# Attention block with a sparse mask: layer-norm rows spread by TensorE, and ScalarE's side work placed in even units

## The chip, the cores and the metric

The kernel runs on the 8 cores of one Trainium2 chip. Each core computes 512 of the 4096 target rows and reads all 4096 source rows; the cores do not talk to each other. The metric is the device time of the slowest core in microseconds. The engines are called by the names of the profile: PE (matrix products), ACT (ScalarE), DVE (VectorE), POOL (GpSimd) and SP, whose queue issues every load.

## The reference, cut to what matters

```python
hs, ht = layer_norm(x, scale, bias), layer_norm(h_target, scale, bias)
q = (ht @ Wq + bq) / sqrt(64);  k = hs @ Wk + bk;  v = hs @ Wv + bv     # 8 heads of 64
logits = where(adj != 0, q @ k.T, -1e30)                                # 4096 x 4096 a head
h = ht + softmax(logits) @ v @ Wo + bo
h = layer_norm(h, scale2, bias2)
out = layernorm(x + h + gelu(h @ W1) @ W2)
```

The data are float32. The kernel keeps that precision by splitting each operand into a high part, rounded by ACT, and the rest, formed by DVE or POOL, and by three products for each (high by high, low by high, high by low).

## The kernel before, in words

**Work.** The source rows are cut into 8 chunks of 512. A chunk is a period p; its 16 units are 4 pairs of heads times 4 tiles of 128 source rows. In this text unit 0 to 15 is the place inside a period (`at` in the code). For each unit PE forms the scores (line 2218, 6 matmuls into the only pair of score banks `s_ps`), ACT takes the exponential (line 1735), DVE multiplies by the edge mask (1913) and adds to the running sums (1932), and PE multiplies the result with v (2229).

**PE's order.** PE works in pairs of units: scores of an even unit u, then half of a fill, which is 24 matmuls (2173) of the projection of the next chunk's k and v, then the scores of u+1, then the two products with v of the units u-2 and u-1. The scores of a unit wait until the exponential of the unit before has read the banks. A fill is finished in units 2, 6, 10 and 14, and ACT then evacuates its two results (`take`, lines 1669 and 1675), DVE the low half of k (1890).

**Side work of ACT.** In between the exponentials ACT also makes the high parts of the next chunk's transposed x (`x_hi`, 1609, into `f_zt`), the two passes over an edge block of 128x1024 (`adj_sizes`, 1692, absolute value, and `edges`, 1699, sign), the high parts of the chunk's mean and standard deviation (`cols_hi`, 1621 and 1622) and the copy of the rank rows (`rank_rows`, 1649). All of it stands behind the exponential of its unit, and behind the evacuations of that unit.

**The order of loads.** SP issues in the order of the code and waits in place. In period p it loads x of chunk p+2, then does `columns_to_rows(p+2)`: it waits for the four columns of statistics of chunk p+2 (`x_cols`, whose low parts DVE writes in lines 1850 and 1851), writes them to memory (1444), reads them back turned into rows, element by element (1451), waits for that, and copies the rows to three more places (1455). Behind it come two tiles of `xt`, then the second edge block of chunk p+1 (`load_adj(p + 1, 1)`, line 1432), two more tiles, and the first edge block of chunk p+2. There is one buffer for edge blocks: each load waits until `edges` has read the one before.

**The head.** Before period 0 the 512 target rows are normalized, transposed, split and multiplied with Wq. The scale and the bias of the norm are loaded to all 128 partitions by a broadcasting load (1435); DVE needs them in lines 1809 and 1816.

Of the kernel before, what the change touches and what calls it, by code (L numbers as in the profile page):

```python
# [1249 lines left out]
def fast(nc, io, scr, mem):  # L1250
# [23 lines left out]
    scale1, bias1, bo_b, scale2, bias2 = (mem["rows"][:, i] for i in range(5))  # L1274
# [3 lines left out]
    bk_row = mem["rows"][0:1, 4]  # L1278
    bk_at = edge[0:1, 1].rearrange("p j t -> p (j t)").bitcast(F32)[:, 0:P]
# [109 lines left out]
    def x_tiles(u, ahead=0):  # L1389

        u += ahead
# [16 lines left out]
    def rank_due(u):  # L1408

        p, at = u // UNITS, u % UNITS  # L1410
        return [1] if u == 7 else [p + 1] if 0 < p < NC - 1 and at == 1 else []

    def sync(sp):
# [28 lines left out]
        def columns_to_rows(c):  # L1442
            sp.wait_ge(x_cols_ok, 2 * c)
            sp.dma_start(scr_cols[c % 2], x_cols[:].rearrange("p r q -> p (r q)").bitcast(F32)).then_inc(rank_dma, 16)
            if c == 1:
                sp.wait_ge(ident_ok, 7)
# [12 lines left out]
        load_rows("ln1_scale", 0, ln1_in)  # L1459
        load_rows("ln1_bias", 1, ln1_in)  # L1460
# [8 lines left out]
        sp.wait_ge(ident_ok, 6)  # L1469
# [66 lines left out]
    def gpsimd(pool):  # L1536
# [4 lines left out]
                           pattern=[[-1, P]], channel_multiplier=1).then_inc(ident_ok, 1)  # L1541
        pool.memset(ones[:], 1.0).then_inc(ident_ok, 1)
        pool.memset(rank_cols, 0.0).then_inc(ident_ok, 1)
        pool.memset(bk_at, 0.0).then_inc(ident_ok, 1)
        pool.wait_ge(ident_ok, 6)
# [47 lines left out]
    def scalar(act):  # L1593
# [30 lines left out]
        def first_cols_hi():  # L1624

            act.wait_ge(x_std_ok, 1)
            act.wait_ge(ident_ok, 8)
            for r, column in ((0, x_mv[:, :, 0:1]), (2, x_std[:].unsqueeze(2))):
                act.activation(x_pad[:, :, :, r].bitcast(F32R), column.broadcast_to([P, QT, 4]), ACT.Copy,
                               scale=(-1.0 if r == 0 else 1.0)).then_inc(x_cols_hi_ok, 1)  # L1630

        def first_rank_rows():

            act.wait_ge(pad_ok, 1)
# [66 lines left out]
        for half in range(2):  # L1701
            weights_hi("Q", half)
        for q in range(QT):
            take(("TQ", q))
        rank_cols_hi()
        take(("Q", 0))
        for k in range(KT):
            x_hi(0, k)
# [83 lines left out]
    def vector(dve):  # L1792
# [199 lines left out]
        moments_of_x(1, 0)  # L1992
        take(("K", 0, 0))
        weights_lo(dve, "V", 1)
        moments_of_x(1, 1)
        for u, (p, m, j) in enumerate(units):
# [21 lines left out]
            for c in moments_done(u - 2):  # L2018
# [81 lines left out]
    def tensor(pe):  # L2100
# [105 lines left out]

        def scores(u):
# [66 lines left out]
        pe.wait_ge(ident_ok, 4)  # L2274
        for q in range(QT):
# [183 lines left out]
```

## Time and profile before

| | |
|---|---|
| median of 3 runs | 641.69 us (640.81 to 641.87) |
| profiled execution, its own time | 638.16 us |
| its span on the slowest core (core 5) | 636.2 us |
| spans of the 8 cores | 629.4 to 636.2 us |
| busy: PE, DVE, ACT, POOL | 89%, 73%, 48%, 11% of the span |
| granted clock of core 5, mean | 0.970 |

PE's busy share counts overlapping matmuls, so it is not a measure of how well the array is used. The periods 1 to 5 run from 133.51 us to 401.71 us by the exponentials of their unit 0; period 6 starts at 401.71 us. What follows the periods is the output projection and the feed-forward layer.

### The profile page before, as it was taken

How to read it: one execution, taken by the hardware profiler on the slowest of the kernel's cores; microseconds unless marked ns; L12 is line 12 of the kernel's file. 1: busy time of each engine (PE TensorE's matmuls, PEld its weight loads, DVE VectorE, ACT ScalarE, POOL GpSimd, SP SyncE). 2: the span in 40 equal slices, each digit the busy share in tenths (PEclk: the TensorE clock that was granted, in tenths of full speed). 3: DMA queues.
4: the chain of work that ended last, by engine and by line, in shares of the span. 5: the costliest groups of instructions: out<-in, count | busy, mean ns of one | idle time of the engine just before them, and what ended most of it. 6: DMA issues, size and time to landing. Idle time of an engine off the chain costs nothing.

```text
span 636.2 us, 9294 instructions; the slowest of 8 cores (629.4 to 636.2 us)
## 1 busy us (share of the span) xinstructions
PE 566.8 (89%) x3539; PEld 371.6 (58%) x3539; DVE 465.1 (73%) x553; ACT 306.3 (48%) x391; POOL 71.9 (11%) x57
## 2 busy tenths in 40 slices
PE   1787989899999999899999989999889996999992
PEld 0554646565665666556656656576534445888871
DVE  5854786788988989889888988887878637434344
ACT  2364454546555665645565466555445532433320
POOL 3320001001001000100100100000000032444421
PEclk9998899999999999999999999999978897999997
DMA  8830254141412141131132112012392020000001
GB/s 230 278 106 16 68 90 128 3 125 42 84 53 67 3 134 47 22 102 51 50 57 79 35 2 66 2 31 70 106 339 85 1 66 2 1 1 1 1 1 70
DMA packets 36073, 43.19 MB, mean 68 GB/s; under 512 B 17377, under 2 KB 17377, under 8 KB 36022
## 3 DMA queue, kind: packets, MB, share of 16 engines
q1 hardware_dynamic: 36022, 42.53, 24.5%
q8 instruction: 30, 0.49, 0.3%
q14 instruction: 21, 0.17, 0.1%
HBM read 41.24 MB, written 1.11 MB: 67 GB/s over the span
## 4 chain that ended last, share of the span: by engine, by line
PE 69%; DVE 10%; ACT 8%; DMA 6%; issue 4%; SPq 1%; ACTq 0%; POOLq 0%; POOL 0%; DVEq 0%
PE f_w_ps L2173 21%; PE f_acc_ps L2229 13%; PE f_s_ps L2218 13%; PE f_acc_ps L2335 7%; ACT f_prob L1735 4%; PE f_acc_ps L2345 3%; PE f_s_ps L2345 3%; DVE f_prob L1913 3%; PE f_w_ps L2155 3%; DMA f_z<-in_x 2%; DMA f_adj<-in_adj_t 2%; DVE f_sums L1932 2%; DMA f_rows<-scr_cols 1%; PE f_w_ps L2243 1%; PE f_acc_ps L2194 1%
## 5 line engine op out<-in xcount | busy, mean ns | idle before, releaser
L1913 DVE TENSOR_TENSOR f_prob<-f_prob,f_edge 128x1024 f32<-128x1024 f32 x128 | 156.4, 1222 | 64.9 <-ACT f_prob L1735 53.6
L1735 ACT ACTIVATE f_prob<-f_s_ps,f_top,f_x_scale 128x1024 f32<-128x1024 f32 x114 | 137.5, 1206 | 96.0 <-PE f_s_ps L2218 81.1
L2173 PE MATMUL f_w_ps<-f_wkv,f_zt 64*128 64x512 f32 x768 | 182.0, 391 | 0.1
L2173 PE MATMUL f_w_ps<-f_zt,f_wkv 64*128 64x512 f32 x720 | 176.0, 391 | 1.9 <-DVE f_kst L1890 1.9
L1932 DVE TENSOR_TENSOR f_sums<-f_sums,f_prob 128x1024 f32<-128x1024 f32 x120 | 147.0, 1225 | 4.2
L2173 PEld LDWEIGHTS f_w_ps<-f_zt,f_wkv 64*128 64x128 f32 x720 | 133.4, 186 | 19.0 <-DVE f_kst L1890 2.3
L2218 PE MATMUL f_s_ps<-f_q,f_kst 64*128 64x512 f32 x768 | 120.3, 415 | 26.8 <-ACT f_prob L1735 19.0
L2173 PEld LDWEIGHTS f_w_ps<-f_wkv,f_zt 64*128 64x128 f32 x768 | 137.8, 186 | 8.9 <-PE f_w_ps L2173 0.5
L2229 PE MATMUL f_acc_ps<-f_prob,f_v 128*64 128x512 f32 x512 | 130.3, 632 | 0.0
L2218 PEld LDWEIGHTS f_s_ps<-f_q,f_kst 64*128 64x128 f32 x768 | 69.3, 186 | 91.1 <-ACT f_prob L1735 40.0
L2229 PEld LDWEIGHTS f_acc_ps<-f_prob,f_v 128*64 128x64 f32 x512 | 32.3, 141 | 62.7 <-issue 54.8
L2063 DVE TENSOR_TENSOR f_hg<-f_prob,f_hg 128x512 fp32r<-128x512 f32 x16 | 28.1, 1759 | 47.0 <-ACT f_hg L1788 47.0
L1578 POOL TENSOR_TENSOR f_w<-f_w_raw,f_w 128x1024 fp32r<-128x1024 f32 x16 | 38.3, 2393 | 189.9 <-ACT f_w L1768 189.9
L2335 PE MATMUL f_acc_ps<-f_hg,f_w 128*128 128x512 f32 (+1 forms) x216 | 48.8, 381 | 3.8 <-DVE f_hg L1886 3.8
L1558 POOL TENSOR_TENSOR f_x_rstd<-f_x_var,f_minus_half 128x4 f32<-128x4 f32 x8 | 13.7, 1708 | 311.7 <-DVE f_x_var L1840 311.7
L2335 PEld LDWEIGHTS f_acc_ps<-f_hg,f_w 128*128 128x128 f32 x216 | 39.5, 204 | 10.8 <-DVE f_hg L1886 4.3
L1669 ACT CAST f_kst<-f_w_ps 128x512 fp32r<-128x512 f32 x32 | 18.8, 587 | 50.0 <-PE f_w_ps L2146 50.0
L1768 ACT CAST f_w<-f_w_raw 128x1024 fp32r<-128x1024 f32 x16 | 16.7, 1048 | 42.8 <-PE f_s_ps L2345 41.6
L1739 ACT ACTIVATE f_prob<-f_s_ps,f_top,f_x_scale 128x512 f32<-128x512 f32 x28 | 20.3, 773 | 21.5 <-PE f_s_ps L2218 21.5
L2345 PE MATMUL f_acc_ps<-f_w,f_hg 128*128 128x512 f32 x96 | 24.5, 392 | 0.5 <-DVE f_hg L2063 0.5
L1890 DVE TENSOR_TENSOR f_kst<-f_w_ps,f_kst 128x512 fp32r<-128x512 f32 x32 | 21.9, 685 | 4.1 <-ACT f_kst L1669 4.0
L1675 ACT ACTIVATE f_v<-f_w_ps,f_x_rstd 128x512 f32<-128x512 f32 x32 | 22.1, 692 | 4.3 <-PE f_w_ps L2146 4.3
(125 smaller groups left out, 462.6 us busy)
## 6 DMA issues: line engine op xcount, KB each, us to landing
f_xt<-in_xt SPq DMA_DIRECT2D x32, 256.0 KB, 3.4
f_adj<-in_adj_t SPq DMA_DIRECT2D x16, 512.0 KB, 4.2
f_w_raw<-in_w SPq DMA_DIRECT2D x4, 2048.0 KB, 16.5
f_z<-in_x SPq DMA_DIRECT2D x28, 256.0 KB, 2.7
f_ht<-in_h_target SPq DMA_DIRECT2D x4, 256.0 KB, 7.0
f_sums<-in_Wq SPq DMA_DIRECT2D x2, 512.0 KB, 9.0
f_v<-in_x SPq DMA_DIRECT2D x1, 1024.0 KB, 11.7
f_sums<-in_Wk SPq DMA_DIRECT2D x2, 512.0 KB, 14.1
```

The lines of the kernel that those rows point to most:

```text
L1578: pool.tensor_tensor(w12[:, f % WR, 1], raw(f), w12[:, f % WR, 0].bitcast(F32), ALU.subtract).then_inc(f_lo_ok, 1)
L1675: act.activation(v_sb[:, c % 2, q], result, ACT.Copy, scale=x_rstd[:, c % 3, q:q + 1]).then_inc(act_took, 1)
L1735: act.activation(prob[:, u % PR], s_ps[:], ACT.Exp, bias=top[:, 3, m:m + 1], scale=scale).then_inc(exp_ok, 2)
L1890: dve.tensor_tensor(kst[:, m, 1], result, kst[:, m, 0].bitcast(F32), ALU.subtract).then_inc(dve_took, 1)
L1913: dve.tensor_tensor(prob[:, u % PR], prob[:, u % PR], edge[:, p % 2, j].unsqueeze(1).broadcast_to([P, 2, T]), ALU.mult).then_inc(prob_ok, 1)
L1932: dve.tensor_tensor(sums[:, m], first, prob[:, u % PR], ALU.add).then_inc(added, 1)
L2063: dve.tensor_tensor(g_lo[:, f % GR], g32[:, f % 2], g_hi[:, f % GR].bitcast(F32), ALU.subtract).then_inc(g_lo_ok, 1)
L2173: last = pe.matmul(task_bank(task), x, y, start=((part, k, i) == (0, 0, 0)), stop=False)
L2218: last = pe.matmul(s_ps[:, h], kst[rows, m, b, j * P:(j + 1) * P], q[rows, m], start=(i == 0), stop=(i == 2))
L2229: last = pe.matmul(acc_ps[rows, m], v_sb[:, p % 2, j, m * P + h * HD:m * P + (h + 1) * HD], prob[:, u % PR, h], start=((p, j) == (0, 0)), ...
L2335: last = pe.matmul(up_bank(f)[:, targets], w12[:, f % WR, b, cols], h2t[a][:, k, targets], start=(k == 0 and i == 0), stop=(k == KT - 1 an ...
L2345: last = pe.matmul(attn_bank(q), g[:, f % GR, cols], w12[:, f % WR, b, D:], start=(f == 0 and i == 0), stop=(f == FT - 1 and i == 2))
```

## The change

The change has four parts.

1. The scale and the bias of the first norm are loaded as one row each to partition 0. PE spreads them over the 128 partitions by a product with a row of ones, into the two score banks, and DVE reads them there. POOL sets the row of ones; counts of `ident_ok` and `pad_ok` move by one.
2. In the periods ACT's side work stands in even units only, behind the exponential and ahead of the evacuations. The edge passes of chunk p+1 move from units 5, 7, 11 and 13 to 0, 4, 8 and 12 (in period 0 to 4, 6, 8 and 14), `x_hi` from 4, 6, 8, 10 to 2, 6, 8, 10, the statistics from unit 4 to unit 6, and `rank_rows` from unit 1 to unit 0. DVE's `cols_lo` moves from unit 5 to unit 6.
3. The head of ACT and DVE is reordered: Wq's high parts between the transposes, `x_hi(0, ...)` around the first q, both edge passes of chunk 0 ahead of unit 0, V's weights ahead of the first k. PE does `rank_sums(1)` ahead of the scores of unit 0.
4. SP loads the first edge block ahead of Wv and the second ahead of `xt` of chunk 1. Its order inside the periods stays.

```diff
-    scale1, bias1, bo_b, scale2, bias2 = (mem["rows"][:, i] for i in range(5))
+    bo_b, scale2, bias2 = (mem["rows"][:, i] for i in range(2, 5))
+    scale1, bias1 = (mem["s_ps"][:, i] for i in range(2))
+    ones_row = mem["rows"][0:1, 3, 0:P]
...
-    def x_tiles(u, ahead=0):
+    def x_tiles(u):
         p, at = u // UNITS, u % UNITS
         if p == 0:
-            return [(1, at)] if at < QT else [(2, at - 10)] if 10 <= at < 10 + QT else []
-        return [(p + 2, (at - 4) // 2)] if p + 2 < NC and 4 <= at < 12 and at % 2 == 0 else []
+            return {0: [(1, 0), (1, 1)], 2: [(1, 2), (1, 3)], 10: [(2, 0), (2, 1)], 12: [(2, 2), (2, 3)]}.get(at, [])
+        return [(p + 2, (2, 6, 8, 10).index(at))] if p + 2 < NC and at in (2, 6, 8, 10) else []
+
+    def edge_steps(u):
+        p, at = u // UNITS, u % UNITS
+        steps = {4: (0, 0), 6: (0, 1), 8: (1, 0), 14: (1, 1)} if p == 0 else {0: (0, 0), 4: (0, 1), 8: (1, 0), 12: (1, 1)}
+        return [steps[at]] if p < LAST and at in steps else []
...
-        return [1] if u == 7 else [p + 1] if 0 < p < NC - 1 and at == 1 else []
+        return [1] if u == 7 else [p + 1] if 0 < p < NC - 1 and at == 0 else []
...
-        load_rows("ln1_scale", 0, ln1_in)
-        load_rows("ln1_bias", 1, ln1_in)
+        for i, name in enumerate(("ln1_scale", "ln1_bias")):
+            sp.dma_start(mem["rows"][0:1, i], io[name].unsqueeze(0)).then_inc(ln1_in, 16)
...
+        load_adj(0, 0)
         load_w(2)
-        load_adj(0, 0)
...
+        load_adj(0, 1)
         for k in range(KT):
             load_xt(1, k)
-        load_adj(0, 1)
...
         rank_hi_rows(0)
-        adj_sizes(0, 0)
-        edges(0, 0)
         weights_hi("V", 0)
+        weights_hi("V", 1)
         take(("K", 0, 0))
-        weights_hi("V", 1)
+        adj_sizes(0, 1)
+        edges(0, 1)
         rank_hi_rows(1)
...
+            for c in rank_due(u):
+                rank_rows(c)
+            for c in moments_done(u - 3):
+                scale_of_x(c)
+                cols_hi(c)
+            for i, step in edge_steps(u):
+                (adj_sizes if step == 0 else edges)(p + 1, i)
+            for c, k in x_tiles(u):
+                x_hi(c, k)
             for task in done_tasks(u):
                 take(task)
-            if p < LAST:
-                at = u % UNITS
-                if at in (5, 11):
-                    adj_sizes(p + 1, at // 6)
-                if at in (7, 13):
-                    edges(p + 1, at // 8)
-            for c, q in x_tiles(u):
-                x_hi(c, q)
-            for c in moments_done(u - 1):
-                scale_of_x(c)
-                cols_hi(c)
-            for c in rank_due(u):
-                rank_rows(c)
...
-            for c in moments_done(u - 2):
+            for c in moments_done(u - 3):
                 cols_lo(c)
...
+        def spread_rows():
+            pe.wait_ge(ln1_in, 16 * 2)
+            for i, row in enumerate((scale1, bias1)):
+                last = pe.matmul(row, ones_row, mem["rows"][0:1, i], start=True, stop=True)
+            last.then_inc(pad_ok, 1)
...
         project(("K", 0, 0))
+        rank_sums(1)
         for u in range(0, len(units), 2):
             scores(u)
-            if u == 0:
-                rank_sums(1)
```

The order of ACT's instructions in a period, before: units 4 to 7 of period 1 (`f_prob` is the exponential, `f_zt` x_hi, `f_adj` and `f_edge` the two edge passes, `f_x_cols` the statistics, `f_kst` and `f_v` the evacuations).

```order
L1609 ACTIVATE f_zt<-f_xt,f_cols 128x512
L1614 ACTIVATE f_x_scale<-f_x_rstd 128x4
L1621 ACTIVATE f_x_cols<-f_x_mv 128x4
L1622 CAST f_x_cols<-f_x_std 128x4
L1735 ACTIVATE f_prob<-f_s_ps,f_top,f_x_scale 128x1024
L1692 ACTIVATE f_adj<-f_adj 128x1024
L1735 ACTIVATE f_prob<-f_s_ps,f_top,f_x_scale 128x1024
L1669 CAST f_kst<-f_w_ps 128x512
L1675 ACTIVATE f_v<-f_w_ps,f_x_rstd 128x512
L1609 ACTIVATE f_zt<-f_xt,f_cols 128x512
L1735 ACTIVATE f_prob<-f_s_ps,f_top,f_x_scale 128x1024
L1699 ACTIVATE f_edge<-f_adj 128x1024
```

The statistics stood ahead of the exponential of unit 5 and the first edge pass behind it. The same engine before, units 9 to 13 of period 1:

```order
L1735 ACTIVATE f_prob<-f_s_ps,f_top,f_x_scale 128x1024 x2
L1669 CAST f_kst<-f_w_ps 128x512
L1675 ACTIVATE f_v<-f_w_ps,f_x_rstd 128x512
L1609 ACTIVATE f_zt<-f_xt,f_cols 128x512
L1735 ACTIVATE f_prob<-f_s_ps,f_top,f_x_scale 128x1024
L1692 ACTIVATE f_adj<-f_adj 128x1024
L1735 ACTIVATE f_prob<-f_s_ps,f_top,f_x_scale 128x1024 x2
L1699 ACTIVATE f_edge<-f_adj 128x1024
```

The second edge block's first pass (`f_adj`) stood behind the exponential of unit 11. The same engine now, from the exponential of unit 5 to that of unit 10 of period 1:

```order
L1749 ACTIVATE f_prob<-f_s_ps,f_top,f_x_scale 128x1024 x2
L1622 ACTIVATE f_x_scale<-f_x_rstd 128x4
L1629 ACTIVATE f_x_cols<-f_x_mv 128x4
L1630 CAST f_x_cols<-f_x_std 128x4
L1617 ACTIVATE f_zt<-f_xt,f_cols 128x512
L1677 CAST f_kst<-f_w_ps 128x512
L1683 ACTIVATE f_v<-f_w_ps,f_x_rstd 128x512
L1749 ACTIVATE f_prob<-f_s_ps,f_top,f_x_scale 128x1024 x2
L1700 ACTIVATE f_adj<-f_adj 128x1024
L1617 ACTIVATE f_zt<-f_xt,f_cols 128x512
L1749 ACTIVATE f_prob<-f_s_ps,f_top,f_x_scale 128x1024 x2
```

The statistics now stand behind the exponential of unit 6, and two units later, behind that of unit 8, comes the first pass of the second edge block.

SP's queue in the same period (now; before it stood the same, with other line numbers), from the statistics of chunk 3 on:

```order
L1451 DMA scr_cols<-f_x_cols 128x16
L1458 DMA f_rows<-scr_cols 4x512x1
L1462 DMA f_rows<-f_rows 4x512 x3
L1434 DMA f_xt<-in_xt 128x512 x2
L1439 DMA f_adj<-in_adj_t 128x2x512
L1434 DMA f_xt<-in_xt 128x512 x2
L1439 DMA f_adj<-in_adj_t 128x2x512
```

Here nothing moved: the second edge block of chunk 2 (the first `f_adj`) is issued behind the write and the two reads of the statistics of chunk 3.

## Rows read from the trace of the kernel before

**Rows 1.** The page, part 4: shares of the chain that ended last, by engine.

```profile
PE 69%; DVE 10%; ACT 8%; DMA 6%; issue 4%; SPq 1%; ACTq 0%; POOLq 0%; POOL 0%; DVEq 0%
```

**Rows 2.** Stretches, periods 1 to 5 (133.51 to 401.71 us): their sum and mean.

```profile
sum 268.20, PE 254.27 PEld 162.86 DVE 236.56 ACT 153.54 POOL 9.61; mean PE 50.85 PEld 32.57 DVE 47.31 ACT 30.71 POOL 1.92
```

**Rows 3.** Chain in order of time, stretch without a stall: start, us, what.

```profile
184.79 1.87 PE f_acc_ps L2229 x8
...
197.42 1.87 PE f_acc_ps L2229 x8
```

**Rows 4.** ACT, period 4: start, us, instruction, [idle before <- releaser].

```profile
315.30 1.21 ACT L1735 ACTIVATE f_prob<-f_s_ps,f_top,f_x_scale 128x1024 f32<-128x1024 f32 x1 [0.22 <-PE f_s_ps L2218]
...
319.24 0.72 ACT L1609 ACTIVATE f_zt<-f_xt,f_cols 128x512 fp32r<-128x512 f32 x1
...
335.99 1.06 ACT L1692 ACTIVATE f_adj<-f_adj 128x1024 f32<-128x1024 int32 x1 [1.70 <-DMA f_adj<-in_adj_t]
```

**Rows 5.** PE, same stretch.

```profile
314.18 0.96 PE L2218 MATMUL f_s_ps<-f_q,f_kst 64*128 64x512 f32 x6 [1.39 <-ACT f_prob L1735]
...
321.20 0.96 PE L2218 MATMUL f_s_ps<-f_q,f_kst 64*128 64x512 f32 x6 [0.55 <-ACT f_prob L1735]
```

**Rows 6.** DVE, same stretch.

```profile
317.44 1.22 DVE L1913 TENSOR_TENSOR f_prob<-f_prob,f_edge 128x1024 f32<-128x1024 f32 x1
318.70 1.22 DVE L1932 TENSOR_TENSOR f_sums<-f_sums,f_prob 128x1024 f32<-128x1024 f32 x1
319.84 0.68 DVE L1890 TENSOR_TENSOR f_kst<-f_w_ps,f_kst 128x512 fp32r<-128x512 f32 x1
```

**Rows 7.** SP's queue, same stretch.

```profile
317.55 0.33 SPq L1444 DMA_DIRECT2D scr_cols<-f_x_cols  x1
319.04 0.65 SPq L1451 DMA_DIRECT2D f_rows<-scr_cols  x1
328.11 1.85 SPq L1455 DMA_DIRECT2D f_rows<-f_rows  x3
...
330.99 0.43 SPq L1432 DMA_DIRECT2D f_adj<-in_adj_t  x1
```

**Rows 8.** DMA issues of 328 to 333 us: us to landing last.

```profile
f_adj<-in_adj_t SPq DMA_DIRECT2D x1, 512.0 KB, 5.0
```

**Rows 9.** Who waited for whom, 130 to 430 us: us, times, longest.

```profile
ACT f_adj L1692 <- DMA f_adj<-in_adj_t: 7.6, 4, 2.4
```

**Rows 10.** PE, 39 to 66 us.

```profile
39.37 1.07 PE L2197 MATMUL f_acc_ps<-f_rows,f_edge 1*64 1x512 f32 x2
...
64.58 1.26 PE L2218 MATMUL f_s_ps<-f_q,f_kst 64*128 64x512 f32 x6 [4.38 <-ACT f_prob L1735]
```

**Rows 11.** Stretches after PE's idle: us, PE busy, clock, DMA share, GB/s.

```profile
64.00:66.00 2.00, 1.42 (x8) 0.77 0.88 298
66.00:68.00 2.00, 2.00 (x12) 0.50 0.59 224
```

**Rows 12.** ACT: exponentials of units 8 and 12, period 0, and unit 1, period 1.

```profile
96.83 1.21 ACT L1735 ACTIVATE f_prob<-f_s_ps,f_top,f_x_scale 128x1024 f32<-128x1024 f32 x1 [5.16 <-DVE f_top L1906]
...
117.81 1.21 ACT L1735 ACTIVATE f_prob<-f_s_ps,f_top,f_x_scale 128x1024 f32<-128x1024 f32 x1 [4.60 <-DVE f_top L1906]
...
136.96 1.20 ACT L1735 ACTIVATE f_prob<-f_s_ps,f_top,f_x_scale 128x1024 f32<-128x1024 f32 x1 [2.23 <-PE f_s_ps L2218]
```

**Rows 13.** SP's queue, 95 to 130 us.

```profile
95.43 2.31 SPq L1432 DMA_DIRECT2D f_adj<-in_adj_t  x1
...
114.61 0.33 SPq L1444 DMA_DIRECT2D scr_cols<-f_x_cols  x1
...
129.93 0.43 SPq L1432 DMA_DIRECT2D f_adj<-in_adj_t  x1
```

**Rows 14.** DMA issues of 94 to 102 us.

```profile
f_adj<-in_adj_t SPq DMA_DIRECT2D x1, 512.0 KB, 8.9
```

**Rows 15.** DVE in the head.

```profile
8.32 0.75 DVE L1809 SCALAR_TENSOR_TENSOR f_ht<-f_ht,f_mv,f_rows 128x512 f32<-128x512 f32 x1 [3.55 <-DMA f_rows<-in_ln_bias]
```

More of the change, by code:

```diff
@@ L1445, in columns_to_rows @@
             if c == 1:
-                sp.wait_ge(ident_ok, 7)
+                sp.wait_ge(ident_ok, 8)
             else:
@@ L1468, in sync @@
         load_w(1)
-        sp.wait_ge(ident_ok, 6)
+        sp.wait_ge(ident_ok, 7)
         sp.dma_start(bk_row, io["bk_row"]).then_inc(cols_in, 16)
+        load_adj(0, 0)
         load_w(2)
-        load_adj(0, 0)
         load_x(1, 0)
@@ L1541, in gpsimd @@
                            pattern=[[-1, P]], channel_multiplier=1).then_inc(ident_ok, 1)
+        pool.memset(ones_row, 1.0).then_inc(ident_ok, 1)
         pool.memset(ones[:], 1.0).then_inc(ident_ok, 1)
@@ L1544, in gpsimd @@
         pool.memset(bk_at, 0.0).then_inc(ident_ok, 1)
-        pool.wait_ge(ident_ok, 6)
+        pool.wait_ge(ident_ok, 7)
         pool.memset(bk_at[:, 2:4], 1.0).then_inc(rank_cols_ok, 1)
@@ L1626, in first_cols_hi @@
             act.wait_ge(x_std_ok, 1)
-            act.wait_ge(ident_ok, 8)
+            act.wait_ge(ident_ok, 9)
             for r, column in ((0, x_mv[:, :, 0:1]), (2, x_std[:].unsqueeze(2))):
@@ L1632, in first_rank_rows @@
         def first_rank_rows():
-            act.wait_ge(pad_ok, 1)
+            act.wait_ge(pad_ok, 2)
             act.copy(rank_x[:, 0], pad_ps).then_inc(rank_x_ok, 1)
@@ L1699, in edges @@
             act.activation(edge[:, c % 2, 2 * i:2 * i + 2], sizes, ACT.Sign).then_inc(edge_ok, 1)
[L1701 to L1704, printed above, removed]
+        take(("TQ", 0))
+        take(("TQ", 1))
+        weights_hi("Q", 0)
+        take(("TQ", 2))
+        weights_hi("Q", 1)
+        take(("TQ", 3))
         rank_cols_hi()
+        x_hi(0, 0)
+        x_hi(0, 1)
         take(("Q", 0))
-        for k in range(KT):
-            x_hi(0, k)
+        x_hi(0, 2)
+        x_hi(0, 3)
         scale_of_x(0)
@@ L1715, in scalar @@
         take(("Q", 2))
+        adj_sizes(0, 0)
+        edges(0, 0)
         take(("Q", 3))
         rank_hi_rows(0)
-        adj_sizes(0, 0)
-        edges(0, 0)
         weights_hi("V", 0)
+        weights_hi("V", 1)
         take(("K", 0, 0))
-        weights_hi("V", 1)
+        adj_sizes(0, 1)
+        edges(0, 1)
         rank_hi_rows(1)
@@ L1965, in vector @@
             if q == 0:
-                dve.wait_ge(ln1_in, 16 * 2)
+                dve.wait_ge(pad_ok, 1)
             less_mean(0, q, scale1)
@@ L1992, in vector @@
         moments_of_x(1, 0)
+        weights_lo(dve, "V", 1)
         take(("K", 0, 0))
-        weights_lo(dve, "V", 1)
         moments_of_x(1, 1)
@@ L2274, in tensor @@
         pe.wait_ge(ident_ok, 4)
+        spread_rows()
         for q in range(QT):
@@ L2282, in tensor @@
         project(("K", 0, 0))
+        rank_sums(1)
         for u in range(0, len(units), 2):
             scores(u)
-            if u == 0:
-                rank_sums(1)
             both, parts = fill.get(u, ((), ()))
@@ L2292, in tensor @@
                 for part in parts:
-                    if u == 0 and part == 0:
-                        turn_tops(0)
                     if u not in apart or part == 0:
                         project_both(both, part)
-                    if 0 < u < UNITS and units[u][2] == 0 and part == 0:
+                    if u < UNITS and units[u][2] == 0 and part == 0:
                         turn_tops(units[u][1])
```

3 lines of the change are left out of this document (removed).

## The prediction

> **What bounds the kernel now.** I read the chain of waits first: PE holds 69% of it [rows 1]. Then the periods by stretch: five of them take 268.20 us, 53.64 us each [rows 2]. The chain in a stretch without a stall gives the pace that PE alone would set: its products with v start at 184.79 us and, four units on, at 197.42 us, so four units cost 12.63 us and sixteen 50.5 us [rows 3]. A period therefore loses 3.1 us to waits. The timeline of period 4 shows them: PE waits 1.39 us for the exponential of unit 5, which stood behind ACT's statistics, and 0.55 us for that of unit 7, which started after the x_hi of 319.24 us [rows 4, 5]. ACT itself waits once a period for a load: 1.70 us for the second edge block of the next chunk, in unit 11, and 7.6 us in four such waits altogether [rows 4, 9]. This last wait matters most for the change, since it says when that block is there.
>
> **When the edge block is there.** In period 4 SP issues the write of the statistics at 317.55 us, the read back at 319.04 us, the three copies only at 328.11 us (the read had to land, 9.07 us), and the edge block at 330.99 us [rows 7]. It takes 5.0 us to land [rows 8], so it is there at 335.99 us, where ACT's pass over it starts [rows 4]. From the write of the statistics to the block: 18.44 us, of which nothing depends on PE or on the units. The exponential of unit 6 starts at 315.30 us [rows 4]; I call this moment E6. The block lands at E6 + 20.7 us now. The free-running exponential of unit 8 would end some 7.5 us after E6 (two units are 6.3 us, the exponential 1.21 us), and there the new order places the pass.
>
> **Part 1, the periods.** Two moves act together. The pass over the second block goes from unit 11 to unit 8, and the statistics that stand ahead of its load in SP's queue go from unit 5 to unit 6. New start of the chain: after E6, exponential 1.21 us, mask 1.22 us and addition 1.22 us on DVE, then the low half of k, 0.68 us [rows 4, 6], then the statistics. With hand-overs that is E6 + 4.65 us, against E6 + 2.25 us now (317.55 less 315.30). The block lands at E6 + 4.65 + 18.44 = E6 + 23.1 us. ACT stands still until then. Queued behind the pass are the pass itself (1.06 us), one x_hi (0.72 us, 0.6 of it after the pass) and the exponential of unit 9 (1.21 us), and for that PE waits with the scores of unit 10: they start at E6 + 26.0 us. At PE's own pace they would start 12.63 us after the scores of unit 6, which began at 314.18 us, 1.12 us ahead of E6 [rows 5]: E6 + 11.5 us. The stall is 14.5 us. DVE, with 47.31 us of work in 53.64 us [rows 2], stands too and cannot use the time.
>
> It comes in the periods 1 to 5, where a chunk's statistics stand ahead of the block: 5 x 14.5 = 72.5 us. Bounds: if the statistics were ready as early after E6 as now, 2.4 us less each (60.5); if DVE runs late by one mask, 1.2 us more (78.5). Period 5 has no xt tiles in the queue, perhaps 2 us less, inside these bounds. In period 6 no statistics stand ahead, so no stall.
>
> **Part 2, what the new places give.** The waits of 1.39, 0.55 and 0.55 us and the like go, since ACT has 2.2 us of room between the exponential of an even unit and the next scores, and none of the other moved passes exceeds it. That brings the rest of each period down to 50.5 us: 5 x 3.1 = 15.7 us gained (bounds 12 and 16; below nothing only if an evacuation at the end of the row comes late, of which [rows 3] show no sign).
>
> **Part 3, the clock.** After a stop of 4.38 us PE's six score matmuls take 1.26 us instead of 0.96 us [rows 5, 10], and the granted clock is 0.77 and then 0.50, the lower of its two levels, in the next 4 us [rows 11]. What is lost is (0.23 + 0.50) x 2 us = 1.5 us, 1.6 us with the rest of the next stretch. Each stall of Part 1 ends in such a stretch, and so does the one of Part 4: 6 x 1.6 = 9.6 us (bounds 0, if a stretch stays at full clock, and 18). The 1.39 us stop of [rows 5] had no such effect; its scores took 0.96 us.
> The Trainium skill (TensorE: Matmul & The Clock Gate, section "Wait — 56ns, not 53.3ns?") gives 426.7 ns from start to start of a 512-column matmul at the low clock and 215.7 ns at the high one. An estimate by that page is half of the low time lost: with 4 us of it 2.0 us a stall and 12 us in all, 2.4 us more than the sum takes. The rows above agree with the direction, and the sum keeps their number. It is the rule that speaks most against a change that stops PE once a period.
>
> **Part 4, head and period 0.** DVE waits until 8.32 us for the broadcast bias [rows 15]. The two single rows are small, but PE has to spread them: one float32 product with a single row of input costs 1.07 us [rows 10], so two take 2.1 us, or 4.3 us at the low clock. If the rows land near 3.7 us, DVE goes on between 5.8 and 8.0 us; I take 1.5 us of gain (0.3 to 2.5). Reading the spread rows from the banks costs DVE nothing that I count: its shape and work stay. In the first units the edge passes no longer stand ahead of the exponential of unit 1, which gives up to 8 us there. Two loads take it back. The second edge block of chunk 1, issued at 95.43 us and landed 8.9 us later at 104.3 us [rows 13, 14], is now wanted behind unit 8, whose exponential starts at 96.83 us [rows 12]; a queue that is 6 us earlier brings it only 6 us earlier. Then the first block of chunk 2 is wanted behind unit 0 of period 1: now it is issued 15.3 us after the write of the statistics [rows 13] and needs about 5 us to land. The statistics come 3.9 us after the exponential of unit 12, so the block lands 24.5 us after it, and the exponential of unit 1 of period 1 starts 25.8 us after it. With unit 12 at 114.4 us (117.81 us now [rows 12], less what is left of the head's gain; bounds 110 and 118) that is 140.2 us, against 136.96 us [rows 12]: 3.2 us lost (bounds -1 and +7).
>
> **Sum**, against the profiled execution's own 638.16 us: + 72.5 + 9.6 - 15.7 + 3.2 = 707.8 us. The runs' median, 641.69 us, is 3.5 us above that execution: **711 us**. Adding the bounds in the same direction gives about 685 to 735 us; they are independent, so I take a narrower range.
>
> **Rivals.**
> *The block is in time (faster).* If something had the second edge block landed by E6 + 7.5 us, only Part 2, the head and period 0 (some 5 us of them) would be left: 641.69 - 15.7 - 5 = 621 us. For it speaks that all other moves fit their gaps. Against it: SP's order in the periods is unchanged, the block stands behind the read of the statistics, and even now it lands 13 us too late for unit 8. It would take a load that is not behind that read. 3%.
> *The read back is quick.* If the read took the 1.5 us of the write (319.04 less 317.55 [rows 7]) rather than 9.07 us, the stall would be 14.5 - 7.6 = 6.9 us a period, 5 x 7.6 = 38 us less: 673 us. Against it: it is the same load as now. 3%.
> *The statistics do not slip.* If DVE wrote them ahead of the low half of k and the addition, the stall is 12.1 us and the time 699 us. The code has them behind. 10%, inside the range.
> *The stalls hide in one another (no change).* It would need 14 us of slack between ACT and PE; [rows 5] show that 1.39 us of ACT's lateness reach PE in full. 1%.
> *A longer stop.* Where the stall reaches the loads of x for the next chunk, these come later by the same 14 us, and a second wait opens in units 0 to 3 of the next period: 2 us each would be 721 us. 8%, inside the range.
>
> **Chances.** The forecast with its neighbours 93%, of which 75% for itself. The range of 8 in 10 is 694 to 726 us. About 0.2% of this kernel's time, 1.3 us, can be told from no change: faster 3%, same 1%, slower 96%.
>
> **What would show it.** Right: ACT's longest wait is that of the first pass over the edge block for its load, 14 to 16 us five times in the periods 1 to 5, and the periods take 64 to 68 us each; SP's rows show the same 18.4 us from write to block; PE's granted clock dips once a period; period 6 does not change. Wrong: ACT's pass of unit 8 starts without a wait, or the stops come in other units. The other waits (1.39 and 0.55 us) should be gone from PE, and DVE's first use of the scale should start between 5.8 and 8.0 us.

## The result, and the profile after

| | before | after |
|---|---|---|
| median of the runs | 641.43 us (four runs) | ratio 1.119 (95% interval 1.115 to 1.123), or 717.8 us |
| profiled execution, its own time | 638.16 us | 716.31 us |
| its span on the slowest core | 636.2 us | 714.3 us |
| spans of the 8 cores | 629.4 to 636.2 us | 708.9 to 714.3 us |
| mean granted clock by core | 0.964 to 0.980 | 0.911 to 0.920 |
| from unit 1 of period 1 to unit 1 of period 6 | 268.18 us | 341.93 us |

The forecast was 711 us with a range of 694 to 726 us. In some executions one die runs at a lower granted clock than the other and takes longer; the ratios leave these out, and where the profiled execution of an experiment was one, I read a core that was not touched by it and name the core.

The page of after, part 4, answers to [rows 1]: shares of the chain that ended last, by engine and by line.

```profile
PE 59%; DMA 15%; DVE 12%; ACT 6%; issue 4%; SPq 3%; ACTq 0%; POOLq 0%; POOL 0%; DVEq 0%
PE f_w_ps L2180 18%; PE f_s_ps L2232 11%; PE f_acc_ps L2243 10%; DMA f_rows<-scr_cols 8%; PE f_acc_ps L2347 7%; DMA f_adj<-in_adj_t 6%; DVE f_prob L1920 4%; PE f_acc_ps L2357 3%; DVE f_sums L1939 3%; PE f_s_ps L2357 2%; ACT f_prob L1749 2%; PE f_w_ps L2162 2%; SPq L1462 1%; DMA scr_cols<-f_x_cols 1%; PE f_acc_ps L2201 1%
```

PE has lost ten points. Two transfers have grown: the read back of the statistics (`f_rows<-scr_cols`, from 1% to 8%) and the edge block behind it (`f_adj<-in_adj_t`, from 2% to 6%). Both stand in SP's queue, one behind the other, which points to a load that waits for an older one; SP's rows below show it. The waits of 100 to 500 us, after (who waited for whom: us in all, times, longest), answer to [rows 9]:

```profile
ACT f_adj L1700 <- DMA f_adj<-in_adj_t: 95.1, 7, 16.6
PE f_s_ps L2232 <- ACT f_prob L1749: 92.3, 12, 15.5
```

The 7.6 us of [rows 9] are 95.1 us now, and nearly all of it reaches PE. The five periods, from the exponential of unit 1 to that of the next unit 1, answer to [rows 2] (length, busy time by engine, granted clock, DMA share, GB/s):

```profile
146.88:218.14 71.26, 53.96 (x354) 36.20 (x356) 48.43 (x54) 30.57 (x37) 1.92 (x1) 0.84 0.18 42
218.14:286.68 68.54, 53.14 (x362) 33.72 (x362) 47.33 (x53) 30.61 (x37) 1.92 (x1) 0.88 0.21 47
...
423.58:488.81 65.23, 52.47 (x362) 33.40 (x361) 47.33 (x53) 30.60 (x37) 1.92 (x1) 0.90 0.11 26
```

Now one stop in full. ACT in period 4 of after (start, us, instruction, idle before it and what ended it), as in [rows 4]:

```profile
370.93 1.21 ACT L1749 ACTIVATE f_prob<-f_s_ps,f_top,f_x_scale 128x1024 f32<-128x1024 f32 x1 [1.60 <-PE f_s_ps L2232]
...
377.35 1.21 ACT L1749 ACTIVATE f_prob<-f_s_ps,f_top,f_x_scale 128x1024 f32<-128x1024 f32 x1 [1.25 <-PE f_s_ps L2232]
395.08 1.06 ACT L1700 ACTIVATE f_adj<-f_adj 128x1024 f32<-128x1024 int32 x1 [16.52 <-DMA f_adj<-in_adj_t]
396.04 0.70 ACT L1617 ACTIVATE f_zt<-f_xt,f_cols 128x512 fp32r<-128x512 f32 x1
396.65 1.19 ACT L1749 ACTIVATE f_prob<-f_s_ps,f_top,f_x_scale 128x1024 f32<-128x1024 f32 x1
```

The first row is the exponential of unit 6, E6 = 370.93 us. The pass stands behind unit 8 and starts 16.52 us late. SP's queue in the same stretch, which answers to [rows 7]:

```profile
375.74 0.33 SPq L1451 DMA_DIRECT2D scr_cols<-f_x_cols  x1
377.20 0.65 SPq L1458 DMA_DIRECT2D f_rows<-scr_cols  x1
386.41 1.85 SPq L1462 DMA_DIRECT2D f_rows<-f_rows  x3
...
389.27 0.43 SPq L1439 DMA_DIRECT2D f_adj<-in_adj_t  x1
```

The read back issued at 377.20 us holds the queue until 386.41 us, 9.2 us, as before. The write is issued at E6 + 4.81 us, the block 13.5 us later, and it lands 5.8 us after that, at 395.08 us. PE meanwhile:

```profile
380.56 1.94 PE L2243 MATMUL f_acc_ps<-f_prob,f_v 128*64 128x512 f32 x8
397.89 1.65 PE L2232 MATMUL f_s_ps<-f_q,f_kst 64*128 64x512 f32 x6 [15.40 <-ACT f_prob L1749]
```

It ends its products at 382.50 us and stands for 15.40 us. The five stops of PE in the periods are 15.46, 14.79, 14.41, 15.40 and 12.15 us, 72.2 us together. The last is shorter: in period 5 no xt tile stands between the copies and the block, which is issued 12.44 us after the write (13.53 us in period 4) and lands in 3.65 us (5.81 us). Two more, of 9.57 us and 7.51 us, lie in unit 8 of period 0 and unit 0 of period 1. The granted clock around the stop (stretch, length, PE busy, clock, DMA share, GB/s), as [rows 11]:

```profile
380.00:384.00 4.00, 2.50 (x14) 1.00 0.48 5
...
398.00:400.00 2.00, 2.00 (x10) 0.50 0.00 0
400.00:402.00 2.00, 2.00 (x12) 0.50 0.00 0
402.00:404.00 2.00, 2.00 (x18) 0.88 0.50 131
404.00:408.00 4.00, 4.00 (x28) 1.00 0.00 0
```

PE works from 397.89 us to about 402.5 us at the lower of its two levels, 1.2 GHz, and loses half of these 4.6 us, 2.3 us.

### The profile page after: what moved, and what is told of

It reads as the page before. It is cut to its first block, busy times and chain, and to the rows that moved or that the text cites. A ratio compares the mean times of both kernels' runs of the same rounds, so it can differ in the third digit from the quotient of the medians.

```text
span 714.3 us, 9303 instructions; the slowest of 8 cores (708.9 to 714.3 us)
## 1 busy us (share of the span) xinstructions
PE 577.6 (81%) x3543; PEld 381.9 (53%) x3543; DVE 464.4 (65%) x553; ACT 306.1 (43%) x391; POOL 71.3 (10%) x58
## 2 busy tenths in 40 slices
DMA packets 35789, 42.67 MB, mean 60 GB/s; under 512 B 17347, under 2 KB 17347, under 8 KB 35738
## 3 DMA queue, kind: packets, MB, share of 16 engines
q1 hardware_dynamic: 35738, 42.01, 22.2%
## 4 chain that ended last, share of the span: by engine, by line
PE 59%; DMA 15%; DVE 12%; ACT 6%; issue 4%; SPq 3%; ACTq 0%; POOLq 0%; POOL 0%; DVEq 0%
PE f_w_ps L2180 18%; PE f_s_ps L2232 11%; PE f_acc_ps L2243 10%; DMA f_rows<-scr_cols 8%; PE f_acc_ps L2347 7%; DMA f_adj<-in_adj_t 6%; DVE f_prob L1920 4%; PE f_acc_ps L2357 3%; DVE f_sums L1939 3%; PE f_s_ps L2357 2%; ACT f_prob L1749 2%; PE f_w_ps L2162 2%; SPq L1462 1%; DMA scr_cols<-f_x_cols 1%; PE f_acc_ps L2201 1%
## 5 line engine op out<-in xcount | busy, mean ns | idle before, releaser
L2232 PE MATMUL f_s_ps<-f_q,f_kst 64*128 64x512 f32 x768 | 123.7, 425 | 99.3 <-ACT f_prob L1749 95.5
L2180 PE MATMUL f_w_ps<-f_wkv,f_zt 64*128 64x512 f32 x768 | 193.2, 408 | 0.0
L2180 PE MATMUL f_w_ps<-f_zt,f_wkv 64*128 64x512 f32 x720 | 187.3, 409 | 0.0
L2232 PEld LDWEIGHTS f_s_ps<-f_q,f_kst 64*128 64x128 f32 x768 | 71.8, 192 | 162.2 <-ACT f_prob L1749 116.5
L2180 PEld LDWEIGHTS f_w_ps<-f_zt,f_wkv 64*128 64x128 f32 x720 | 142.8, 199 | 19.6
L2180 PEld LDWEIGHTS f_w_ps<-f_wkv,f_zt 64*128 64x128 f32 x768 | 147.3, 198 | 10.3
L2243 PE MATMUL f_acc_ps<-f_prob,f_v 128*64 128x512 f32 x512 | 125.6, 611 | 0.0
L1700 ACT ACTIVATE f_adj<-f_adj 128x1024 f32<-128x1024 int32 x16 | 16.9, 1056 | 95.1 <-DMA f_adj<-in_adj_t 95.1
L1753 ACT ACTIVATE f_prob<-f_s_ps,f_top,f_x_scale 128x512 f32<-128x512 f32 x28 | 20.3, 774 | 16.6 <-PE f_s_ps L2232 16.6
L1617 ACT ACTIVATE f_zt<-f_xt,f_cols 128x512 fp32r<-128x512 f32 x32 | 22.3, 714 | 10.5 <-PE f_w_ps L2153 10.5
## 6 DMA issues: line engine op xcount, KB each, us to landing
f_sums<-in_Wk SPq DMA_DIRECT2D x2, 512.0 KB, 14.4
```

Of the source, the lines that this page charges most:

```text
L1617: act.activation(zt[c % 2][0][:, k], xt[:, k], ACT.Copy, scale=scale_col[:, k:k + 1]).then_inc(x_hi_ok, 1)
L2180: last = pe.matmul(task_bank(task), x, y, start=((part, k, i) == (0, 0, 0)), stop=False)
L2232: last = pe.matmul(s_ps[:, h], kst[rows, m, b, j * P:(j + 1) * P], q[rows, m], start=(i == 0), stop=(i == 2))
L2243: last = pe.matmul(acc_ps[rows, m], v_sb[:, p % 2, j, m * P + h * HD:m * P + (h + 1) * HD], prob[:, u % PR, h], start=((p, j) == (0, 0)), ...
```

## The experiments

The theory: the stops come from one place, the edge block's load behind the read back in SP's queue, met by a pass that stands three units earlier. The rivals: the later statistics alone cause them, or the even places themselves do, or the new head.

**The block ahead in the queue.** The changed kernel, with one load moved in the periods 1 to 6.

```diff
             if p + 3 < NC:
                 load_x(p + 3, 0)
                 load_x(p + 3, 1)
+            if p + 1 < NC:
+                load_adj(p + 1, 1)
             if p + 2 < NC:
                 columns_to_rows(p + 2)
...
-            if p + 1 < NC:
-                load_adj(p + 1, 1)
```

> Edit: in the periods 1 to 6 SP issues the second edge block of chunk p+1 ahead of the write and read back of the statistics of chunk p+2; nothing else of the changed kernel moves. Theory (the stop of ACT behind unit 8 is the load that stands behind the read back): the five waits of 15 us on that load go, and with them the low clock after each; 5 x (15.4 + 2.4) = 89 us less than the changed kernel's 718 us, so about 629 us, and no wait of ACT on an edge block over 2 us in the periods 1 to 6. The waits of period 0 (10.1 us) and of unit 0 of period 1 (7.1 us) stay. Rival (the moved passes do not fit their gaps, the load only hides it): about 640 us or more, with PE waiting for exponentials in other units.

Measured: the lowest run is 635.59 us; core 5 of the profiled execution has a span of 630.5 us, against 712.4 us of the same core in after. Its waits of 100 to 500 us, and then its whole stretch of five periods:

```profile
ACT f_adj L1700 <- DMA f_adj<-in_adj_t: 16.4, 2, 8.8
```

```profile
145.92:403.44 257.52, 253.23 (x1794) 160.80 (x1796) 236.76 (x262) 152.90 (x181) 9.61 (x5) 0.99 0.24 56
```

All five waits behind unit 8 of the periods are gone, the two of unit 8 of period 0 and unit 0 of period 1 stay, and a period takes 51.5 us in place of 68.4 us. The theory holds: nothing but the place of one load was changed. The five periods are 84.4 us shorter, of which 72.2 us are the stops themselves. I had expected 89 us, so the run lies above the 629 us expected.

**Statistics back in unit 4.** The changed kernel, with the statistics at their old place and everything else at the new ones.

```diff
-            for c in moments_done(u - 3):
+            for c in moments_done(u - 1):
                 scale_of_x(c)
                 cols_hi(c)
...
-            for c in moments_done(u - 3):
+            for c in moments_done(u - 2):
                 cols_lo(c)
```

> Edit: the changed kernel with the statistics back at unit 4 on ACT and unit 5 on DVE. Theory: the block lands 2.4 us earlier after the exponential of unit 6, so each of the five stops is 13 us in place of 15.4 us, 12 us less in all, less the waits of ACT for the statistics that come back (up to 1.4 us a period): 706 to 712 us. Rival (the statistics' slip is the cause of the stop, not the pass's place): the stops go, below 660 us.

The lowest run is 712.7 us; I read core 0, with a span of 689.7 us. Its pass over the block still waits in every period, for example:

```profile
169.76 1.06 ACT L1700 ACTIVATE f_adj<-f_adj 128x1024 f32<-128x1024 int32 x1 [10.44 <-DMA f_adj<-in_adj_t]
236.59 1.06 ACT L1700 ACTIVATE f_adj<-f_adj 128x1024 f32<-128x1024 int32 x1 [12.19 <-DMA f_adj<-in_adj_t]
304.24 1.06 ACT L1700 ACTIVATE f_adj<-f_adj 128x1024 f32<-128x1024 int32 x1 [12.34 <-DMA f_adj<-in_adj_t]
```

The rival that the late statistics alone cause the stops falls: 8.5 to 12.3 us of 13.3 to 16.6 us stay. From pass to pass 66.8, 67.7, 67.7 and 64.4 us go by, against 68.7, 68.1, 69.2 and 65.6 us in after: about 1.2 us less, though PE's stop in period 2 is 3.7 us shorter (11.08 us against 14.79 us). The rest is taken back in unit 4, where ACT now waits for POOL:

```profile
280.31 0.21 ACT L1622 ACTIVATE f_x_scale<-f_x_rstd 128x4 f32<-128x4 f32 x1 [3.86 <-POOL f_x_rstd L1566]
```

PE's scores at 283.17 us wait 2.74 us behind it. What I had missed is period 0, where the second block of chunk 1 and the first block of chunk 2 stand behind statistics as well: its two waits are 2.67 and 0.77 us on core 0 (10.14 and 7.11 us in after), and the exponential of unit 1 of period 1 comes at 131.22 us, 15.7 us earlier. That is most of the 24.6 us by which core 0 is shorter (the five periods give the other 8.8 us), and it is why the 12 us that I expected were too small for this core. How much of it the time of all 8 cores would show stays open: the lowest run, 712.7 us, lies just above the 706 to 712 us expected, and one die had the lower clock in each run.

**The head alone.** The kernel before with the new head of ACT, DVE, PE and SP; in the periods everything stands as before. Against the changed kernel, the edge passes alone (`x_hi`, the statistics and the rank rows go back in the same way):

```diff
...
+            if p < LAST:
+                at = u % UNITS
+                if at in (5, 11):
+                    adj_sizes(p + 1, at // 6)
+                if at in (7, 13):
+                    edges(p + 1, at // 8)
...
-            for i, step in edge_steps(u):
-                (adj_sizes if step == 0 else edges)(p + 1, i)
...
```

> Edit: the kernel before with the head's part of the change alone (rows spread by PE, order of ACT, DVE, PE and loads ahead of unit 0); the side work of ACT in the units stands as before. Theory: the head gives 1 to 2 us at unit 0 and some 6 us at unit 1, and the reading back of the statistics in period 0 and the waits of units 8 to 12 give part of it back: 634 to 640 us. Rival: the head's gain is lost wholly before unit 17: 641 us.

Median 632.52 us, ratio 0.986 (0.980 to 0.992): a gain of 5 to 13 us, a little more than expected (634 to 640 us). The profiled core 4 has a span of 632.6 us; the exponential of unit 1 of period 1 comes at 134.19 us (136.96 us in [rows 12]), the five periods then take 268.84 us, as before. So the rival that the head causes the loss falls, and 2.8 us of the gain have a place. The rest of the ratio's gain I could not put to a stage.

**A quick read back.** The changed kernel; the rows of statistics are read in the order in which they lie in memory, so that each element goes to another place than the computation needs. The time of the read is changed, not the queue.

```diff
-                sp.dma_start(rank_raw[0:4].rearrange("r (q p) -> r q p", q=QT),
-                             scr_cols[c % 2].rearrange("p (r q) -> r q p", r=4)).then_inc(rank_dma, 16)
+                sp.dma_start(rank_raw[0:4],
+                             scr_cols[c % 2].rearrange("(r a) b -> r (a b)", r=4)).then_inc(rank_dma, 16)
```

> Edit: the changed kernel, the statistics read back as plain rows of 2 KB each, not element by element (so the rows hold the statistics in another order: part of the computation is changed). Theory: the read takes about 1.5 us in place of 9.2 us, and each of the five stops of ACT is 7.7 us shorter; with the stop in unit 0 of period 1 about 45 us less than the changed kernel: 666 to 675 us. Rival (the stop has another end, such as the x tiles ahead of the block): less than 15 us gained.

One run, 673.51 us. SP's queue in one period:

```profile
335.14 0.33 SPq L1451 DMA_DIRECT2D scr_cols<-f_x_cols  x1
336.60 0.27 SPq L1458 DMA_DIRECT2D f_rows<-scr_cols  x1
338.12 1.85 SPq L1462 DMA_DIRECT2D f_rows<-f_rows  x3
```

The read takes 1.5 us in place of 9.2 us. The Trainium skill ("DMA: Bandwidth & Descriptors", section "Rules for kernel authors") has a strided last dimension become one descriptor for each element and advises to make it contiguous; the same 8 KB in the two forms agree with that: over the whole kernel q1 moves 35738 packets in after and 21430 here, 2044 fewer for each of the seven reads of 2048 elements. PE's stop is shorter by as much (core 4, near 280 us; 14.41 us in after):

```profile
280.40 1.65 PE L2232 MATMUL f_s_ps<-f_q,f_kst 64*128 64x512 f32 x6 [6.53 <-ACT f_prob L1749]
```

I had worked out 6.9 us. The total agrees for another reason than the one given: the cores range from 648.9 us (core 4, clock 0.960) to 671.4 us (core 0, clock 0.915). So the slowest core is slow by its clock, and that the total falls into the expected range is luck. Core 0 shows 0.81 in every stretch from 293 to 343 us, in which it hardly stops (PE is busy for 49.89 of the 50 us):

```profile
299.00:301.00 2.00, 2.00 (x14) 0.81 0.47 174
...
307.00:309.00 2.00, 2.00 (x17) 0.81 0.00 0
```

Core 4 is 65 us shorter than core 0 of after, not 45 us (38 us in the prediction). Its five periods give 44.9 us, and the exponential of unit 1 of period 1 comes 20.5 us earlier: the read stands in period 0 too, and the wait behind unit 8 there falls from 10.14 to 1.47 us.

**The block ahead everywhere.** In period 0 as well: the second block of chunk 1 right behind its statistics' rows, its second pass in unit 10, and the first block of chunk 2 ahead of the next statistics.

```diff
-        steps = {4: (0, 0), 6: (0, 1), 8: (1, 0), 14: (1, 1)} if p == 0 else {...}
+        steps = {4: (0, 0), 6: (0, 1), 8: (1, 0), 10: (1, 1)} if p == 0 else {...}
...
         columns_to_rows(1)
+        load_adj(1, 1)
...
-        load_adj(1, 1)
         load_x(3, 0)
         load_x(3, 1)
+        load_adj(2, 0)
         columns_to_rows(2)
         for k in range(KT):
             load_xt(3, k)
-        load_adj(2, 0)
...
```

> Edit: as the run before with the block ahead of the statistics in the periods, and the same in period 0: the second block of chunk 1 right behind the read back of chunk 1's statistics (ahead of the xt tiles and the late rows), its second pass in unit 10 in place of 14, the first block of chunk 2 ahead of the statistics of chunk 2. Theory: the two stops that were left, 10 us behind unit 8 of period 0 and 7 to 11 us at unit 0 of period 1, go with the low clock after each (2.4 us); about 18 us less than the kernel with the block first in the periods alone (635 us): 612 to 620 us. Rival (period 0 is bound by the loads of x and the read back, so another wait takes their place): 625 us or more.

Median 623.52 us, ratio 0.970 (0.963 to 0.976). No pass waits for its block any more. But the time lies above the 612 to 620 us expected. In period 0 two loads of x stand behind three rows for late layers, as they did in after. There DVE took the first of them only at 102.96 us, behind ACT's stop; now it is ready at 91.6 us and waits. DVE and then ACT:

```profile
99.31 0.69 DVE L1836 BATCH_NORM_STATS2 f_x_stats<-f_z 128x6 f32<-128x512 f32 x1 [7.72 <-DMA f_z<-in_x]
```

```profile
115.60 1.21 ACT L1749 ACTIVATE f_prob<-f_s_ps,f_top,f_x_scale 128x1024 f32<-128x1024 f32 x1 [14.31 <-DVE f_top L1913]
```

**Old places with the block ahead.** The head alone (above) with the same move of the load in the periods: it tells what the even places are worth once the block is early. Against the head alone:

```diff
+            if p + 1 < NC:
+                load_adj(p + 1, 1)
             if p + 2 < NC:
                 columns_to_rows(p + 2)
...
-            if p + 1 < NC:
-                load_adj(p + 1, 1)
```

> Edit: the kernel before with the head's part of the change and SP issuing the second edge block ahead of the statistics in the periods; the side work of ACT stands in its old units. Theory (the even places are worth the 1.39 and 0.55 us waits of PE each period, the load was worth at most 1.7 us): periods of 52.5 to 53 us, 627 to 631 us in all, so 10 us or more above the kernel with even places and the block first everywhere. Rival (the even places are worth nothing once the block is early): within 3 us of it, apart from period 0.

Median 631.48 us, ratio 0.979 (0.969 to 0.990). The five periods of this kernel, and those of the one before it (the block ahead everywhere):

```profile
132.38:398.45 266.07, 253.48 (x1802) 163.42 (x1800) 237.66 (x265) 153.53 (x180) 9.61 (x5) 1.00 0.23 55
```

```profile
135.09:390.62 255.53, 252.14 (x1800) 162.00 (x1798) 236.94 (x264) 152.99 (x181) 9.60 (x5) 1.00 0.24 60
```

53.2 us a period against 51.1 us. With the block early the even places give 2.1 us a period, 10.5 us in all; the early block alone gives the old places 0.6 us (268.84 less 266.07 us over five). The medians of the two kernels differ by 8.0 us and not by 10.5 us, since unit 1 of period 1 comes 2.7 us earlier at the old places (132.38 us). So the places of the change are good, and the queue that feeds them was not moved with them. The rival that the even places themselves cost falls.

**The x tiles ahead too.** The kernel with the block ahead everywhere, with the last two tiles of x of chunk 2 moved up.

```diff
         load_adj(1, 1)
-        for k in range(KT):
-            load_xt(2, k)
+        load_x(2, 2)
+        load_xt(2, 0)
+        load_xt(2, 1)
+        load_x(2, 3)
+        load_xt(2, 2)
+        load_xt(2, 3)
...
-        load_x(2, 2)
-        load_x(2, 3)
         load_x(3, 0)
```

> The kernel with the block ahead in every chunk, and in period 0 the last two tiles of x of chunk 2 issued right behind the edge block and among the xt tiles of chunk 2, ahead of the three broadcast rows of the late layers. Theory: in period 0 DVE stood 7.72 us for that tile of x (issued at 88.42 us behind the rows, landed at 99.3 us), and ACT's exponential of unit 12 waited 14.31 us for DVE behind it. Issued near 82 us the tile lands near 90 us, the wait of DVE goes nearly whole, and unit 12 and all that follows come 6 to 7.5 us earlier: 616 to 618 us against a kernel before of 641.5 us, ratio 0.960 to 0.964. Rival: PE's fill or ACT's other work takes the place of the wait, since DVE has then 8 us more of work waiting for PE's results: less than 2 us come through, 621 to 624 us.

Median 613.42 us (611.42 to 615.28), ratio 0.955 (0.950 to 0.960). DVE's wait is gone, and the exponential of unit 12 comes at 108.98 us in place of 115.60 us, that of unit 1 of period 1 at 128.31 us in place of 135.09 us. The five periods are the same 255.53 us:

```profile
128.31:383.84 255.53, 252.33 (x1800) 162.12 (x1798) 237.12 (x264) 152.98 (x182) 9.60 (x5) 1.00 0.24 60
```

The median is 10.1 us below that of the kernel it is built on, and below the 616 to 618 us expected; 6.8 us of it are those of period 0, the rest I could not put to a stage. This kernel is faster than both: some 28 us less than before, 104 us less than after.

## Why the prediction was right or wrong, point by point

**The mechanism** was named with its place, its queue and its number: the pass in unit 8 waits for a block that stands behind the read back, five times, with period 6 free of it. The trace after and the first experiment show it. The sizes that were named as signs were met in part: ACT's five waits are 13.3 to 16.6 us (forecast 14 to 16 us), the periods 65.2 to 71.3 us (64 to 68 us), and of PE's small waits one of 0.61 us a period is left.

**Part 1, the stops.** Forecast 5 x 14.5 = 72.5 us, measured 72.2 us. That agreement is partly luck of two errors. A full stop is 14.4 to 15.5 us: the block is issued at nearly the forecast moment (the write at E6 + 4.81 for 4.65 us), but from the write to its landing it is 19.34 us in period 4 where [rows 7, 8] gave 18.44 us; 0.8 us of that is the block's landing, 5.81 us for 5.0 us. Period 5, with 12.15 us, gives back 2.3 to 3.3 us, the "perhaps 2 us" that I had left inside the bounds.

**Part 2, the rest of a period.** Forecast 50.5 us, from [rows 3]. The kernels without any stop show 51.1 us (255.53 us over five), so 0.6 us a period stay, 3.0 us in all. It is one wait a period, of 0.61 us in PE's scores, in after at 363.58 us, where the stretch of [rows 3] had none. The gain was over-sized by it.

**Part 3, the clock.** This term was mis-sized most. The periods take 341.93 us, of which 72.2 us are stops and 255.53 us the undisturbed pace; 14.2 us are left. Six stops end in or just before that stretch (five and the 7.51 us one ahead of unit 2 of period 1), so each costs 2.4 us on the average, where the sum had 1.6 us each and 8.0 us here. Behind the six stops PE works for 3.9 to 5.8 us at 0.50, and half of that is 2.0 to 2.9 us, 15.2 us together, near the 14.2 us. Read in the same way, the stop of 4.38 us has 3.4 us at 0.50 behind it, 1.7 us lost: there PE was back for half a microsecond before the clock fell, while in after the clock had fallen during each stop. So the one row lies at the low end. The length of the stop does not order the cost: behind 12.15 us come 3.9 us at 0.50, behind 15.40 us 4.6 us, behind 7.51 us 5.2 us. In the kernel with the statistics back in unit 4, PE stops five times for 2.74 us; twice nothing follows, twice 3.4 us at 0.50, and once, in period 4, 6.2 us (core 0; PE, then the clock):

```profile
351.14 1.65 PE L2232 MATMUL f_s_ps<-f_q,f_kst 64*128 64x512 f32 x6 [2.74 <-ACT f_prob L1749]
```

```profile
350.00:351.00 1.00, 0.00 (x0) 0.72 0.00 0
...
356.00:357.00 1.00, 1.00 (x8) 0.50 0.07 1
357.00:358.00 1.00, 1.00 (x12) 0.87 0.33 2
```

The estimate by the Trainium skill ("TensorE: Matmul & The Clock Gate", section "Wait — 56ns, not 53.3ns?") stood at 2.0 us a stall and is nearer than mine. Its two rates are in the trace: fill matmuls of 512 columns come in pairs that start 0.43 us apart from 399.34 us on and 0.22 to 0.23 us apart at 378.6 us. An estimate by the page with the measured 4.6 us in place of my 4 us is the same 2.3 us as for this stop above.

**Part 4, the head.** DVE's first use of the spread rows starts at 7.60 us (8.32 us in [rows 15]), inside the 5.8 to 8.0 us, but the gain is 0.7 us, where the sum took 1.5 us. PE's two spreading products are what it waits for:

```profile
3.81 3.75 PE L2218 MATMUL f_s_ps<-f_rows 1*128 1x512 f32 x4 [3.81 <-DMA f_rows<-in_ln_bias]
```

```profile
7.60 0.75 DVE L1816 SCALAR_TENSOR_TENSOR f_ht<-f_ht,f_mv,f_s_ps 128x512 f32<-128x512 f32 x1 [3.05 <-PE f_s_ps L2218]
```

They take 3.75 us, near the 4.3 us that I had named for the low clock. The granted clock reads 1.00 in this stretch, so that the low level as the cause is not shown.

**Part 4, period 0.** This step failed. I had set unit 12 at 114.4 us; it came at 120.19 us, since the pass of unit 8 waited 10.14 us. ACT in period 0, answering to [rows 12]:

```profile
100.79 1.06 ACT L1700 ACTIVATE f_adj<-f_adj 128x1024 f32<-128x1024 int32 x1 [10.14 <-DMA f_adj<-in_adj_t]
...
120.19 1.21 ACT L1749 ACTIVATE f_prob<-f_s_ps,f_top,f_x_scale 128x1024 f32<-128x1024 f32 x1 [5.25 <-DVE f_top L1913]
...
145.91 1.06 ACT L1700 ACTIVATE f_adj<-f_adj 128x1024 f32<-128x1024 int32 x1 [7.11 <-DMA f_adj<-in_adj_t]
146.88 1.19 ACT L1749 ACTIVATE f_prob<-f_s_ps,f_top,f_x_scale 128x1024 f32<-128x1024 f32 x1
```

I had counted on a queue 6 us earlier; the block was issued at 91.62 us against 95.43 us in [rows 13], 3.8 us. That is 2.2 us of the 5.8 us by which unit 12 is late; the low clock behind PE's stop of 9.57 us, 4.9 us at 0.50, costs 2.4 us more, of which the sum had 1.6 us in Part 3. The rest stays open. Behind unit 12 the chain to unit 1 of period 1 took 26.7 us where I had 25.8 us, mostly since the block landed in 7.0 us and not in 5. With its share of the clock term the forecast for that exponential was 141.8 us; it is 146.88 us, 5.1 us later.

**After the periods.** I had counted no change. The last stage is 5.6 us shorter, 225.49 us for 231.06 us, and the change has no part in it: core 6 of before has 225.46 us. First core 5 and core 6 of before, then core 0 of after:

```profile
405.14:636.20 231.06, 207.48 (x1090) 139.03 (x1086) 136.98 (x154) 92.21 (x128) 44.23 (x24) 0.93 0.16 53
403.94:629.40 225.46, 200.94 (x1090) 136.36 (x1086) 137.01 (x154) 92.12 (x128) 44.22 (x24) 0.96 0.16 55
```

```profile
488.81:714.30 225.49, 200.94 (x1090) 137.16 (x1086) 136.93 (x154) 90.76 (x126) 44.26 (x24) 0.96 0.16 55
```

PE's busy time is the same 200.94 us in the two rows with the clock at 0.96: the core that was the slowest of before had a stretch at a lower clock there, 0.82 from 461 to 500 us.

**The sum.** 707.8 us were forecast for the profiled execution, 716.31 us came. The parts: periods + 8.9 us (stops - 0.3, rest + 3.0, clock + 6.2), period 0 + 5.1 us, last stage - 5.6 us, together + 8.4 us. The 3.5 us that I had added for the median is 1.5 us here (717.8 less 716.31 us). So the forecast is 7 us short, 1%, by a clock term and a period 0 that were too small, 14 us together. Half of that was covered by a core's draw in the last stage and by the smaller step to the median, which is luck.

**The rivals.** "The block is in time" (621 us) had its one condition, a load that is not behind the read; the first experiment makes it and gives 630.5 us on core 5, and with period 0 mended 623.5 us. "The read back is quick" holds as a mechanism (6.53 us for 6.9 us). "The statistics do not slip" did not occur: DVE wrote them behind the low half of k, as the code has it, and the write came at E6 + 4.81 us. "A longer stop" by late loads of x did not occur: of the waits of 100 to 500 us none longer than 1.5 us is for x or the rows. "The stalls hide in one another" did not occur either: 92.3 us of waits reach PE.

## What to carry to other kernels

When work is moved earlier on an engine, move its load too: read in the in-order queue what each load stands behind, from issue to landing, and compare that moment with the new place of its first use. A transfer that is waited for inside a queue (here 9.1 us for 8 KB, element by element) belongs behind every load whose user comes first. Where a stop is forecast, price the low clock behind it from several stops and not from one, and look at the first round of a loop apart, since its queue has another order.

## What was not expected of the hardware

- What a stop of PE costs behind it does not follow its length. Six stops of 7.51 to 15.46 us are followed by 3.9 to 5.8 us of work at 1.2 GHz, 2.0 to 2.9 us lost; of five stops of 2.74 us two cost nothing and one 3.1 us. Experiment one shows the counter-case: with waits of at most 0.61 us its clock stays at 1.00 from 208 to 250 us.
- Two products with one row of input and 512 columns took 3.75 us in the head, 0.94 us for each of the 4 recorded matmuls, in the first PE work of the kernel; one such product at 39.37 us took 1.07 us for its 2 ([rows 10]). The granted clock reads 1.00 in both places, and the cause stays open.
- The read back costs 9.2 us in one form and 1.5 us in the other for the same bytes.
- Cores of one execution differ in clock by more than their own stops explain: core 0 of the quick-read kernel worked at 0.81 from 293 to 343 us, where core 4 shows 1.00 up to its next stop, and again from 355 to 410 and from 418 to 450 us; its span is 22 us longer than that of core 4.
